# Bias of the output projection added by VectorE in place, and loads and stores of the attention part on two queues

### What is the reference?

```python
# x: (16, 4096, 1024) f32; 16 heads of 64; windows of 256 rows, step 128
qkv = x @ W_qkv + b_qkv
# per head and window: 64 x 64 scores between channels, summed over the window's rows
attn = softmax(einsum('bhndw,bhnew->bhnde', qw, kw) * 64 ** -0.5)
o = einsum('bhnde,bhnew->bhndw', attn, vw)       # put back as rows of 1024
x = layernorm(x + o @ W_out + b_out)             # called y1 in the kernel
h = silu(x @ w_gate.T / 127) * (x @ w_up.T / 127)    # hidden 3072
x = layernorm(x + h @ w_down.T / 127)
```

### What was edited?

GpSimd no longer adds the bias to `xr`. VectorE adds the residual as soon as the rows are loaded, and then adds the bias to `y1` in place, before the statistics. The queue of SyncE holds only the loads of `xr` in the attention part (and the two transposing loads of the first FFN group, placed at rows 54 and 56); the stores of `y1b` and `y1` are issued by ScalarE behind its own normalization, the store of the even row behind the first O evacuation of the step. The last two rows are normalized and stored within the first FFN pair, behind the copies of M4 and M5, and the wait for all `y1b` stores stands behind them.

```diff
@@ -151,6 +151,7 @@
     s_qkev, s_atev = sem("qk_evac"), sem("aT_evac")
     s_nmax, s_ssub, s_asum, s_arec, s_abf = (sem("negmax_done"), sem("ssub_done"), sem("asum_done"),
                                              sem("arecip_done"), sem("a_done"))
+    s_biased = sem("y_bias")
     s_resid, s_bn, s_mv, s_nmean = sem("resid"), sem("bn_stats"), sem("mean_var"), sem("minus_mean")
     s_c1, s_csub, s_cadd, s_c22, s_c11 = (sem("M1_t"), sem("minus_C21"), sem("plus_C12"), sem("C22"),
                                           sem("C11"))
@@ -161,7 +162,7 @@
     s_a, s_b = sem("M4_copy"), sem("M5_copy")
     s_sg21, s_sg12, s_sg11, s_sg22 = sem("silu21"), sem("silu12"), sem("silu11"), sem("silu22")
 
-    s_const, s_xrb, s_veps, s_rstd = sem("consts"), sem("xr_bias"), sem("var_eps"), sem("rstd_done")
+    s_const, s_veps, s_rstd = sem("consts"), sem("var_eps"), sem("rstd_done")
     s_nmr = sem("minus_mean_rstd")
     s_wsum, s_ysum, s_t = sem("w_sum"), sem("y_sum"), sem("M4_minus_M5")
 
@@ -269,10 +270,6 @@
                 g.dma_start(wd[:, 3 * b:3 * b + 3, :],
                             wd_h.ap()[3 * b:3 * b + 3].transpose([1, 0, 2])).then_inc(s_wd[b], 16)
 
-            def add_bias(r):
-                g.wait_ge(s_xr[r % XR], 16 * (r // XR + 1))
-                g.tensor_tensor(xr[:, r % XR, :], xr[:, r % XR, :], bo[:, :], ALU.add).then_inc(s_xrb, 1)
-
             def root(r):
                 k = r % 4
                 g.wait_ge(s_mv, r + 1)
@@ -295,18 +292,12 @@
             g.dma_start(wout[:, :, :], wout_h.ap()).then_inc(s_wo, 16)
             g.memset(nhalf[:, :], -0.5).then_inc(s_const, 1)
             g.wait_ge(s_const, 1)
-            g.wait_ge(s_bo, 16)
-            add_bias(0)
-            add_bias(1)
             for i in range(NSTEP):
                 if i % 4 == 1 and i // 4 + 2 < NQ:
                     x_quad(i // 4 + 2)
                 if i >= 2:
                     for r in (2 * (i - 2), 2 * (i - 2) + 1):
                         root(r)
-                    for r in (2 * (i - 2) + 2, 2 * (i - 2) + 3):
-                        if r < NRT:
-                            add_bias(r)
                 p = (i - 3) // 2
                 if 0 <= p < NP:
                     if i % 2 == 1:
@@ -375,20 +366,13 @@
             q.dma_start(bv[:, :], bv_h.ap()).then_inc(s_bias, 16)
             q.dma_start(bo[:, :], bout_h.ap().broadcast_to([128, D])).then_inc(s_bo, 16)
             q.dma_start(ident[:, :], ident_h.ap()).then_inc(s_ident, 16)
-            for r in range(XR):
+            for r in range(NRT):
                 xr_load(r)
-            for r in range(NRT):
-                if 1 <= r and r + XR - 1 < NRT:
-                    xr_load(r + XR - 1)
-                q.wait_ge(s_norm, r + 1)
-                q.dma_start(y1_h.ap()[128 * r:128 * (r + 1), :], y1[:, r % 3, :]).then_inc(s_y1st[r % 3], 16)
-                q.wait_ge(s_y1b, r + 1)
-                q.dma_start(y1b_h.ap()[128 * r:128 * (r + 1), :], y1b[:, r % 2, :]).then_inc(s_y1bst[r % 2], 16)
-                if r in (51, 53):
+                if r in (54, 56):
                     q.wait_ge(s_wst, 64 * NP)
                     for k in range(2):
                         q.wait_ge(s_y1bst[k], 16 * 4)
-                    yraw_load(0, (r - 51) // 2)
+                    yraw_load(0, (r - 54) // 2)
             for k in range(3):
                 q.wait_ge(s_y1st[k], 16 * ((NRT - k + 2) // 3))
             for k in range(2):
@@ -710,7 +694,7 @@
 
                 if r < NRT:
                     v.wait_ge(s_proj, r + 1)
-                    v.wait_ge(s_xrb, r + 1)
+                    v.wait_ge(s_xr[r % XR], 16 * (r // XR + 1))
                     src = unit_of("p", r)
                 else:
                     v.wait_ge(s_down, r - NRT + 1)
@@ -727,6 +711,11 @@
 
             def stats(r):
                 v.wait_ge(s_resid, r + 1)
+                if r < NRT:
+                    if r == 0:
+                        v.wait_ge(s_bo, 16)
+                    v.tensor_tensor(y1[:, r % 3, :], y1[:, r % 3, :], bo[:, :], ALU.add).then_inc(s_biased, 1)
+                    v.wait_ge(s_biased, r + 1)
                 for k in range(2):
                     v.bn_stats(bst[:, r % 2, k, :], y1[:, r % 3, 512 * k:512 * (k + 1)]).then_inc(s_bn, 1)
                 v.wait_ge(s_bn, 2 * (r + 1))
@@ -831,6 +820,12 @@
                     a.wait_ge(s_y1b, r + 1)
                 a.activation(y1[:, r % 3, :], y1[:, r % 3, :], AF.Identity, bias=nmr[:, r % 4, :],
                              scale=rstd[:, r % 4, :]).then_inc(s_norm, 1)
+                if r < NRT:
+                    a.dma_start(y1b_h.ap()[128 * r:128 * (r + 1), :], y1b[:, r % 2, :]).then_inc(s_y1bst[r % 2], 16)
+
+            def y1_store(r):
+                a.wait_ge(s_norm, r + 1)
+                a.dma_start(y1_h.ap()[128 * r:128 * (r + 1), :], y1[:, r % 3, :]).then_inc(s_y1st[r % 3], 16)
 
             def wa_load(i):
                 a.dma_start(wa[:, i % 2], wa_h.ap()[i % NP]).then_inc(s_wa[i % 2], 16)
@@ -858,6 +853,8 @@
                     normalize(2 * (i - 3))
                 if 1 <= i <= NGW:
                     o_evac(i - 1, 0)
+                if i >= 3:
+                    y1_store(2 * (i - 3))
                 if i < NGW:
                     a.wait_ge(s_ssub, i + 1)
                     if i:
@@ -867,8 +864,7 @@
                     o_evac(i - 1, 1)
                 if i >= 3:
                     normalize(2 * (i - 3) + 1)
-            normalize(NRT - 2)
-            normalize(NRT - 1)
+                    y1_store(2 * (i - 3) + 1)
 
             def silu(dst, src):
                 return a.activation(dst[:, :], src, AF.Silu, scale=INV127)
@@ -879,8 +875,6 @@
                     a.wait_ge(s_h22, i)
                 silu(sg22, cc[:, i % 2, 0:512]).then_inc(s_sg22, 1)
 
-            for k in range(2):
-                a.wait_ge(s_y1bst[k], 16 * (NRT // 2))
             for i in range(NP * NG):
                 a.wait_ge(s_m4, i + 1)
                 if i >= 2:
@@ -892,7 +886,13 @@
                 if i:
                     a.wait_ge(s_t, i)
                 a.activation(cb[:, :], bank_y[:, :], AF.Copy).then_inc(s_b, 1)
-                if i % NP == 0 and i:
+                if i == 0:
+                    for r in (NRT - 2, NRT - 1):
+                        normalize(r)
+                        y1_store(r)
+                    for k in range(2):
+                        a.wait_ge(s_y1bst[k], 16 * (NRT // 2))
+                elif i % NP == 0:
                     normalize(NRT + 8 * (i // NP) - 1)
                 a.wait_ge(s_m2, i + 1)
                 if i:
```

### What does the profiler show before the change?

The page is one execution under the profiler, slowest core; times in us unless marked ns, Lnnn a source line. Parts: engine busy times, 40 slices in busy tenths (PEclk is TensorE's granted clock), DMA queues, the critical chain, the costliest instruction groups (busy, mean ns, idle before and its releaser), DMA issues.

```text
span 2605.2 us, 40176 instructions; the slowest of 8 cores (2594.4 to 2605.2 us)
## 1 busy us (share of the span) xinstructions
PE 2477.0 (95%) x14100; PEld 1153.3 (44%) x14336; DVE 1357.9 (52%) x1764; ACT 775.5 (30%) x938; POOL 842.1 (32%) x739
## 2 busy tenths in 40 slices
PE   5999979999849999999999999999999999999998
PEld 2454434444424444444444444444444444444443
DVE  1365545555617635652763565276356527635652
ACT  0344334333433312321331232133123213312321
POOL 2056656766551132214123221412322141232210
PEclk8999989999969999999999999999999999999999
DMA  9376767676868453452444345244434524443422
GB/s 177 60 192 212 211 187 220 193 218 183 251 157 223 154 136 138 149 164 106 157 154 136 138 148 164 107 156 154 137 137 150 163 107 156 154 137 137 150 74 89
DMA packets 154916, 406.35 MB, mean 156 GB/s; under 512 B 76000, under 2 KB 77024, under 8 KB 139104
## 3 DMA queue, kind: packets, MB, share of 16 engines
q1 hardware_dynamic: 112704, 169.40, 20.2%
q10 hardware_dynamic: 27648, 176.17, 19.6%
q0 software_dynamic: 14368, 58.20, 11.2%
HBM read 317.23 MB, written 105.91 MB: 162 GB/s over the span
## 4 chain that ended last, share of the span: by engine, by line
PE 74%; POOL 9%; DMA 9%; issue 3%; ACT 3%; SPq 1%; DVE 0%; POOLq 0%; ACTq 0%; DVEq 0%
PE unit L567 44%; PE unit L641 25%; DMA xr<-x 7%; POOL wsum L252 5%; ACT y1b L829 1%; POOL xr L274 1%; ACT y L832 1%; PE unit L456 1%; DMA wqkv_bf<-wqkv 1%; PE unit L469 1%; PE unit L526 1%; PE unit L444 1%; POOL rstd L283 1%; SPq L386 1%; DMA y1b_scr<-y1b 1%
## 5 line engine op out<-in xcount | busy, mean ns | idle before, releaser
L641 PE MATMUL unit<-wd_bf,h 128*128 128x512 bf16 x3011 | 661.1, 379 | 3.2
L567 PE MATMUL unit<-y_sums_b,wb 128*128 128x512 bf16 x2258 | 509.7, 379 | 2.4
L343 POOL TENSOR_TENSOR ca<-ca,cb 128x1024 f32<-128x1024 f32 x96 | 225.0, 2343 | 872.6 <-ACT cb L894 871.9
L641 PEld LDWEIGHTS unit<-wd_bf,h 128*128 128x128 bf16 x3072 | 300.6, 98 | 362.5
L726 DVE TENSOR_TENSOR y<-unit,xr 128x1024 f32<-128x1024 f32 x128 | 156.6, 1223 | 556.4 <-PE unit L641 450.4
L567 PE MATMUL unit<-yraw,wa 128*128 128x512 bf16 x1504 | 363.1, 382 | 30.4 <-ACT ca L888 24.7
L567 PE MATMUL unit<-y_sums_a,wa 128*128 128x512 bf16 x1506 | 361.8, 380 | 5.4 <-DVE y L726 3.8
L567 PEld LDWEIGHTS unit<-y_sums_b,wb 128*128 128x128 bf16 x2304 | 225.6, 98 | 272.5 <-issue 1.1
L832 ACT ACTIVATE y<-y,nmr,rstd 128x1024 f32<-128x1024 f32 x128 | 158.8, 1241 | 548.8 <-POOL nmr L286 541.9
L768 DVE TENSOR_TENSOR cc<-unit,ca 128x1024 f32<-128x1024 f32 x96 | 117.6, 1225 | 302.3 <-POOL ca L343 302.3
L567 PEld LDWEIGHTS unit<-yraw,wa 128*128 128x128 bf16 x1536 | 150.8, 98 | 212.7 <-issue 33.4
(11 more groups left out here) (60 smaller groups left out, 2170.0 us busy)
## 6 DMA issues: line engine op xcount, KB each, us to landing
wa<-wa_scr ACTq DMA_DIRECT2D x96, 1024.0 KB, 5.1
wb<-wb_scr ACTq DMA_DIRECT2D x96, 768.0 KB, 4.4
xr<-x SPq DMA_DIRECT2D x64, 512.0 KB, 5.6
y_scr<-y SPq DMA_DIRECT2D x64, 512.0 KB, 3.9
xr<-y_scr SPq DMA_DIRECT2D x64, 512.0 KB, 3.3
out<-y SPq DMA_DIRECT2D x64, 512.0 KB, 2.6
y1b_scr<-y1b SPq DMA_DIRECT2D x64, 256.0 KB, 4.4
raw<-wgu POOLq DMA_DIRECT2D x12, 1024.0 KB, 8.0
```

The costliest lines, as they stand in the source:

```text
L343: g.tensor_tensor(ca[:, i % 2, :], ca[:, i % 2, :], cb[:, :], ALU.subtract).then_inc(s_t, 1)
L567: mm = t.matmul(bank[:, 512 * gu:512 * (gu + 1)], w[:, 128 * dc:128 * (dc + 1)], y_of[m][:, dc, :], start=begin and dc == 0, stop=dc == 3, ...
L641: mm = t.matmul(down_ps[rt % 4][:, 512 * k:512 * (k + 1)], h[:, hc, 128 * rt:128 * (rt + 1)], wd[:, hc, 512 * k:512 * (k + 1)], start=(hc ...
```

### How fast was the old version?

| | before |
|---|---|
| time, median of 3 runs | 2611.26 us (2610.68 to 2612.26) |
| time of the profiled execution | 2606.77 us |
| its span on the slowest core | 2605.2 us |
| span of the fastest core | 2594.4 us |
| TensorE (PE) busy | 2477.0 us, 95% |
| VectorE (DVE) busy | 1357.9 us, 52% |
| ScalarE (ACT) busy | 775.5 us, 30% |
| GpSimd (POOL) busy | 842.1 us, 32% |
| DMA mean | 156 GB/s |

### Did it help?

Run time went down by 1.6%.

The changed kernel takes 2571.5 us against 2611.8 us in the same measurement; the ratio is 0.9841, with a 95% interval of 0.9819 to 0.9864, so 1.6% faster. The forecast was 2566 us, between 2545 and 2597. Times are medians of all runs (of two for the kernel with the old passage), while the ratios leave out runs in which a whole die was slow at a lower granted clock: without those, the changed kernel took 2567.1 to 2572.6 us and the kernel before 2610.7 to 2612.3 us.

A forecast was written before the change was run, and what follows sets the result against it. TensorE was taken as nearly the bound in attention, held by a slightly slower loop through stores, loads and GpSimd's bias. Gains of 20 us (waits), 5 (clock) and 20 (passage) sum to 45: 2611 - 45 = 2566 us, between 2545 and 2597.

The forecast's parts named there:

- nothing would change behind the passage: Rest of the FFN, from 776 us on: nothing changes.
- a loop that runs a little slower than TensorE: Attention part: normalization, store, load, bias and residual form one loop; Q and K products idled 20.7 us between 230 and 650 us.
- The change cuts this loop: loads no longer follow stores, and the 2.35 us bias leaves GpSimd: Attention part: both edits cut the loop of normalization, store, load, bias and residual; Q and K waits about 27 us.
- VectorE gains two additions per step ... they should fit into its waits: Attention part: additions of about 1.2 us each should fit, as VectorE was busy 50.4 of 100 us.
- the 77 us that were counted as their busy time: VectorE's additions in all; in the slower rival (0.07) they, or late stores, hold the residuals, with about 2630 us.
- I take back 20, as slow stores can still hold a buffer of y1: Attention part, 130 to 690 us: of about 27 us of Q and K waits, 20 us are regained.
- The clock's 5 us: Attention part: a clock of 0.93 in one stretch follows from the pauses and should give 5 us more.
- The wait moves behind seven products, so most of it is covered: Passage to the FFN: the 13.67 us wait for the last y1b store, ahead of M4's copy, is mostly covered.
- 20 forecast: Passage to the FFN: 20 us gained from the moved wait and loads leaving the chain, where TensorE idles 43 of 86 us.
- The cost that the forecast set against it: Passage to the FFN: stores share ScalarE's queue with the first weight loads, which costs some of the gain; no separate size.

The follow-up runs named there:

- the kernel with the old passage: Changed kernel with the last two normalizations, their stores and the wait for all y1b stores put back ahead of the first FFN pair; 2573.0 us, ratio 0.9849.

### Why was the prediction right, and where it was not?

Two parts of the trace are named here: the stretch, from the first residual to the softmax exponential of the last window, and the passage, from there to the second FFN pair's copy of M5. Their times are means of the eight cores unless a core is named. Before, they were 585.0 and 83.7 us, after the change 557.4 and 67.2 us.

**The time and the range held.** 45 us were forecast (2611 to 2566) and 40.3 us measured (2611.8 to 2571.5). That nothing would change behind the passage held too: the rest of the FFN is 1816.7 us on the slowest core in both.

**The main cause is the bias that left GpSimd.** Put on VectorE alone, with loads and stores in one queue as before and the old passage, the kernel takes 2572.5 us (ratio 0.9848, 0.9832 to 0.9863), against 2571.5 us (0.9841, 0.9819 to 0.9864) for the whole change. Before, GpSimd waited 173.5 us between 130 and 650 us for residual rows, with the weight sums and the roots of the next step standing behind that wait in its order, and ScalarE waited 176.0 us for those roots. One turn of this loop took 19.9 us against the 19.35 us of an undisturbed step, and a load of 12.35 us made it 26.6 us. With the bias alone moved, ScalarE's wait is 20.6 us. The forecast called this a loop that runs a little slower than TensorE; what cost time was that it had no slack. In every fourth step GpSimd also loads four input tiles (1 MB), called the input load below, and the slow load of rows above ran beside it. The steps that follow the issue of an input load hold 25.7 of the 27.6 us that the stretch gained; the others went only from 19.5 to 19.3 us each.

**The step that failed: "The change cuts this loop: loads no longer follow stores, and the 2.35 us bias leaves GpSimd".** The forecast let both edits cut the loop, and it named as the loop only normalization, store, load, bias and residual; the weight sums and roots behind the bias were in the chain and left out. Loads that follow stores cost nothing measurable once the bias is gone: that run's stretch is 556.3 us with the shared queue and 557.4 us with two. The two queues and the new passage with the bias put back on GpSimd kept 12.0 of the 27.6 us in the stretch, and the slowest core of that profile took 2577.1 us. There GpSimd's wait for rows fell from 173.5 to 13.2 us, so the early loads do break the old loop, but between 230 and 650 us the Q and K products waited 20.9 us, as much as the 20.7 us before, now for residuals held by stores. The Trainium skill, page "DMA: Bandwidth & Descriptors", section "Issuing engines are not separate DMA queues", says that transfers of any issuing engine run on the same 16 DMA engines and interleave. The trace agrees: with the addition of the bias left out, a store issued by ScalarE 0.56 us behind an input load issued by GpSimd took 17.64 us to land; in the changed kernel, issued 2.1 us ahead of that load, the same store took 8.2 us.

**"VectorE gains two additions per step ... they should fit into its waits": right for the stretch, with luck in it, and not for the passage.** One addition takes 1226 ns, where GpSimd's took 2350. (The Trainium skill, page "GPSIMD Engine Reference", section "Key points", has VectorE about twice as fast for elementwise work; the rows agree, 1.9 times.) The luck is in the timing: leaving the additions out made the stretch longer, 571.0 against 557.4 us, since GpSimd then issued the input load just ahead of a `y1` store. With that load held behind the store and still no additions, the stretch is 549.4 us; with the additions and the load issued some 7 us earlier, 551.6 us. Between those two the additions cost 2.2 us in the stretch and 4.3 us in the passage (67.3 against 63.0 us), not the 77 us that were counted as their busy time; the two differ in the place of the load as well, so this is an estimate. In the passage the traces show where they cost: on every core the addition of the last row but one took 4.8 us beside GpSimd's sums for the FFN, so the last residual came 8.3 us after the one before it, against 3.4 to 4.2 us without the additions, and TensorE waited 6.0 us for it.

**"I take back 20, as slow stores can still hold a buffer of y1": the right mechanism, sized about right.** Of 27 us of Q and K waits the forecast counted 20 as gained, and 5 more for the clock. The stretch gave 23.0 us on the slowest core and 27.6 us as a mean, against these 25. The clock's 5 us were not measured apart; between 130 and 690 us the granted clock was 0.98 before and 0.99 after. What remains is the residual's wait for stores, 31.0 us. It isn't inherent: with the input load issued earlier, and all else as changed, the stretch came to 551.6 us.

**"The wait moves behind seven products, so most of it is covered": mis-sized.** The wait is ScalarE's for the last `y1b` stores, 13.67 us before. The passage gave 15.7 us on the slowest core against 20 forecast. The old order of the last two rows, put back, costs only 4.7 us (71.9 against 67.2 us), because ScalarE's first SiLU reuses the same buffers and waits 9.81 us for the same stores. Of the mean gain of 16.5 us, 7.6 us came with the bias alone, with the passage's order as before. The cost that the forecast set against it, weight loads in the stores' queue, did not show ahead of the last residual: from the last exponential to there it is 40.5 us, as with the bias alone moved and all stores on SyncE's queue.

**What stays open.** The queues and the new passage shorten the passage by 8.9 us beyond the bias alone (76.1 to 67.2 us), but the times of the two kernels differ by 1 us within overlapping intervals, so whether the slowest core gains from them in the mean of many runs was not settled. Open too is why the input load lands in 12.4 us when it is issued some 7 us earlier, ahead of GpSimd's four stores of weight sums, and in 22.6 us right behind them (both on core 0).

### What carries over to other kernels?

Look in the chain for a turn that returns to the same line once per step and compare its length with the step of the busiest engine: where they are nearly equal, any wait inside it counts fully, so look for the step in which a large transfer lengthens it. The cure here was to take the work that waits out of the engine that has other links of the loop behind it. Price an added operation by the slack of its engine in the stage, and then ask what the moved timing does to the transfers that this engine or its followers issue. Where a trial takes work away and gets slower, see whether a large transfer has changed places with a small one, as it had here.

### What was not expected of the hardware?

A 512 KB store on one queue can be slowed by a load on another: in the changed kernel the stores of `y1` land in 7.5 us as a median, against 3.9 us before, and the slowest beside each input load in 16 to 24 us (core 2). From the page of the kernel after (KB each, median us from issue to landing):

```profile
xr<-x SPq DMA_DIRECT2D x64, 512.0 KB, 6.3
y_scr<-y ACTq DMA_DIRECT2D x64, 512.0 KB, 7.5
```

Some 3.5 us in the time of issue of one load, from 0.56 us ahead of a store to 2.9 us behind it (246.2 and 243.3 us on core 0), decide over 20 us of the kernel: without bias, the wait that moved it took the stretch from 571.0 to 549.4 us.

The addition of the bias on VectorE and two sums on GpSimd, on different buffers, held each other up. From the timeline of the kernel after, core 2, 713 to 723 us (start us, us, what; in brackets the idle time before it and what ended it):

```profile
713.33 9.06 POOL L267 TENSOR_TENSOR y_sums_b<-yraw 128x2048 bf16<-128x2048 bf16 x2
...
713.68 4.79 DVE L717 TENSOR_TENSOR y<-y,bo 128x1024 f32<-128x1024 f32 x1
...
722.03 1.44 PE L551 MATMUL unit<-y_sums_a,wa 128*128 128x512 bf16 x3 [6.01 <-DVE y L710]
```

This addition, of the last row but one, took 4.78 to 4.79 us on all eight cores, where 62 of the 64 took 1.23 us or less. It ended 1.1 us after the first sum (4.06 us long), and the second sum took 5.04 us, against 4.06 us in the kernel without the additions.
